# VectorE's output step moved behind the row minimum, mask halves in heads four and five, and three GpSimd drains in the expert blocks

**Trace summary.** One profiled execution on the slowest core, in us unless ns is written; L12 is line 12 of the kernel. 1 busy time (PEld: TensorE's weight loads), 2 busy tenths in 40 slices (PEclk: granted clock), 3 DMA queues, 4 the chain that ended last, 5 costly groups with the idle time before them and its releaser, 6 DMA issues. The chain is left out here.

```text
span 831.1 us, 24525 instructions
## 1 busy us (share of the span) xinstructions
PE 784.5 (94%) x8886; PEld 688.8 (83%) x8886; DVE 671.8 (81%) x1488; ACT 657.0 (79%) x1047; POOL 305.9 (37%) x674
## 2 busy tenths in 40 slices
PE   5799999999999999999999999995899999999992
PEld 4568888888888888888888888874899999999992
DVE  6888888888888888888888888885888788888870
ACT  5489999899889988988998899993466676778750
POOL 6311224244254252342442533323404343354343
PEclk9899999999999999999999999998999999999997
DMA  9931202022021020220220201016635575758621
GB/s 290 257 95 28 46 2 59 21 40 59 2 59 41 20 60 22 39 59 13 49 51 9 59 28 34 27 27 224 215 116 143 154 225 150 231 151 247 193 27 22
DMA packets 54645, 74.76 MB, mean 90 GB/s; under 512 B 4732, under 2 KB 47356, under 8 KB 54524
## 3 DMA queue, kind: packets, MB, share of 16 engines
q1 hardware_dynamic: 45372, 56.34, 21.6%
q0 software_dynamic: 9152, 16.85, 12.1%
HBM read 65.68 MB, written 16.37 MB: 99 GB/s over the span
## 5 line engine op out<-in xcount | busy, mean ns | idle before, releaser
L908 PE MATMUL ps<-ident,scores 128*128 128x128 f32 x2048 | 275.6, 278 | 2.9 <-DVE probsT L821 1.4
L908 PEld LDWEIGHTS ps<-ident,scores 128*128 128x128 f32 x2048 | 227.0, 141 | 53.6 <-ACT probsT L499 20.4
L499 ACT COPY probsT<-ps 128x512 f32<-128x512 f32 x384 | 212.4, 588 | 59.5 <-PE ps L908 59.5
L473 ACT ACTIVATE scores<-scores,row_min 128x2048 f32<-128x2048 f32 x127 | 256.2, 2017 | 1.6 <-DVE row_min L706 1.6
L706 DVE CUSTOM_DVE_ANT_0 scores<-ps,mask,row_min 128x1024 f32<-128x1024 f32 x128 | 164.3, 1284 | 31.2 <-DVE row_min L684 20.8
L684 DVE CUSTOM_DVE_ANT_0 scores<-ps,mask 128x1024 f32<-128x1024 f32 x128 | 156.5, 1223 | 35.9 <-PE ps L891 32.9
L891 PE MATMUL ps<-keysT,queriesT 96*128 96x512 f32 x512 | 156.1, 422 | 5.6 <-issue 2.4
L927 PE MATMUL ps<-probsT,values 128*32 128x128 f32 x4096 | 137.9, 276 | 0.8 <-DVE outT L828 0.8
L927 PEld LDWEIGHTS ps<-probsT,values 128*32 128x32 f32 x4096 | 104.2, 109 | 21.8 <-issue 21.8
L1347 POOL DMA_INDIRECT out<-y_sb,ids x43 | 76.2, 1772 | 117.2 <-ACT y_sb L1407 104.4
L891 PEld LDWEIGHTS ps<-keysT,queriesT 96*128 96x128 f32 x512 | 86.1, 191 | 23.6 <-DVE row_min L706 8.6
(11 more groups left out here) (227 smaller groups left out, 1070.3 us busy)
## 6 DMA issues: line engine op xcount, KB each, us to landing
w_raw<-in_L_ffn_W SPq DMA_DIRECT2D x32, 1024.0 KB, 7.1
mask<-in_adj POOLq DMA_DIRECT2D x16, 512.0 KB, 6.3
slots_x<-probsT SPq DMA_DIRECT2D x16, 260.0 KB, 7.8
x_in_sb<-slots_x SPq DMA_DIRECT2D x16, 260.0 KB, 2.9
scores<-in_L_gnn_x SPq DMA_DIRECT2D x4, 512.0 KB, 7.7
x_q<-in_x SPq DMA_DIRECT2D x16, 128.0 KB, 2.2
probsT<-in_x SPq DMA_DIRECT2D x1, 2048.0 KB, 14.6
values<-in_L_gnn_v SPq DMA_DIRECT2D x1, 2048.0 KB, 18.5
```

Of the source, the lines that this page charges most:

```text
L473: nc.scalar.activation(buf, buf, ACT.Exp, bias=row_min[:, 1, g % 4:g % 4 + 1], scale=-1.0, accum_out=row_sum[:, bass.ds(t * H + g, 1)]).th ...
L499: nc.scalar.copy(probsT[:, g, BPG * grp:BPG * grp + BPG, :], t_ps[grp % 2][:, :].rearrange("p (c n) -> p c n", n=P)).then_inc(act_ev, 1)
L908: last = nc.tensor.transpose(t_ps[grp % 2][:, i * P:i * P + P], scores[:, h % SM, m:m + P], ident[:, :])
```

**Old kernel.**

| what | value |
|---|---|
| median of 3 runs | 833.5 us (832.8 to 835.46) |
| the profiled execution's own time | 832.86 us |
| its span in the profile | 831.1 us |
| TensorE clock granted, share of full speed | 0.983 |

**Reference program.**

```python
# attention, per head of 32 features
scores = jnp.einsum('hnd,hmd->hnm', q, k)             # q = layernorm(x) * SCALE
scores = jnp.where(adj > 0, scores, NEG_FILL)         # adj is 2048 x 2048
attn = jax.nn.softmax(scores, axis=-1)
x = x + jnp.einsum('hnm,hmd->hnd', attn, vv)          # heads side by side
# experts, on layernorm(x)
w, idx = jax.lax.top_k(xf @ Wg + bg, 2)
w = jax.nn.softmax(w, axis=1)
for e in range(16):
    h = jax.nn.gelu(xf @ W1[e] + b1[e], approximate=False)
    out = out + combine[:, e:e + 1] * (h @ W2[e] + b2[e])
x = x + out
```

**Patch.** In a tile's last head (h = 7), VectorE's output step of the tile before (the reciprocal of the row sums, the multiplication, the copy of the ranks) moves from between the two halves of the row minimum to behind the second half and behind the copy of the third group. The mask's halves for the next tile are made after heads three and four (counted from zero) instead of three and six. GpSimd gets a drain after it has read the row numbers of blocks 2, 8 and 14.

```diff
                         op0=ALU.add, op1=ALU.min, accum_out=row_min[:, 0, h % 4:h % 4 + 1]).then_inc(first_min, 1)
-                if phase != FIRST and h == 7:
-                    dve.wait_ge(exp_done, H * it)
-                    wait(dve, att_ready, it - 1)
-                    nc.vector.reciprocal(r_den[:, :], row_sum[:, bass.ds((it - 1) * H, H)]).then_inc(den_ready, 1)
-                    dve.wait_ge(den_ready, it)
-                    dve.wait_ge(o_tr, it)
-                    wait(dve, x1_ready, it - 1)
-                    nc.vector.tensor_tensor(att[:, :].rearrange("p (h d) -> p h d", d=DH),
-                                            a_ps[:, 0:D].rearrange("p (h d) -> p h d", d=DH),
-                                            r_den[:, :].unsqueeze(2).to_broadcast([P, H, DH]), ALU.mult).then_inc(att_ready, 1)
-                    if to_route(it) is not None:
-                        copy_ranks(to_route(it))
                 route_step_at(it, h, 0)
...
                     copy_group(t, g, 2)
+                if phase != FIRST and h == 7:
...
+                    if to_route(it) is not None:
+                        copy_ranks(to_route(it))
                 route_step_at(it, h, 1)
-                if phase in (FIRST, MID) and h in (3, 6):
-                    mask_half(it + 1, h // 6, 1 - odd)
+                if phase in (FIRST, MID) and h in (3, 4):
+                    mask_half(it + 1, h - 3, 1 - odd)
...
             read_meta(s, s % 2, loads_to(s))
+            if s in (2, 8, 14):
+                nc.gpsimd.drain()
```

More of the change, by code:

```diff
@@ L724, in tile @@
                     copy_group(t, g, 2)
+                if phase != FIRST and h == 7:
+                    dve.wait_ge(exp_done, H * it)
+                    wait(dve, att_ready, it - 1)
+                    nc.vector.reciprocal(r_den[:, :], row_sum[:, bass.ds((it - 1) * H, H)]).then_inc(den_ready, 1)
+                    dve.wait_ge(den_ready, it)
+                    dve.wait_ge(o_tr, it)
+                    wait(dve, x1_ready, it - 1)
+                    nc.vector.tensor_tensor(att[:, :].rearrange("p (h d) -> p h d", d=DH),
+                                            a_ps[:, 0:D].rearrange("p (h d) -> p h d", d=DH),
+                                            r_den[:, :].unsqueeze(2).to_broadcast([P, H, DH]), ALU.mult).then_inc(att_ready, 1)
+                    if to_route(it) is not None:
+                        copy_ranks(to_route(it))
                 route_step_at(it, h, 1)
-                if phase in (FIRST, MID) and h in (3, 6):
-                    mask_half(it + 1, h // 6, 1 - odd)
+                if phase in (FIRST, MID) and h in (3, 4):
+                    mask_half(it + 1, h - 3, 1 - odd)
                 if phase != FIRST and h in (1, 5):
```

**Predicted.** The prediction took TensorE to set the pace in the attention stage, with short holes. From 833.5 us it took 6 for the closed wait, added 1 given back and took 0.5 for the final drain: 828 us, range 824 to 832.5.

**Effect.** Run time went down by 1.2%.

The kernel after takes 823.46 us (median of 4 runs, 823.2 to 823.57), against 833.18 us before. The ratio is 0.9877 with a 95% interval of 0.9859 to 0.9895, so 8.7 to 11.7 us are gone. The profiled execution took 823.2 us, with a span of 821.5 us and a granted clock of 0.979.

A forecast was written before the change was run, and what follows sets the result against it.

The forecast's parts named there:

- A wait of 0.44 us per tile for the second half of the row minimum would close: Attention tile's last head: TensorE's wait before the second half of the next scores closes, some 6 us over all tiles.
- the late start of the next tile: Next tile's first head: the moved block comes before L684, giving back about 0.1 us per tile, 1 us in all.
- The tile's output reaches GpSimd 2 us later: Attention tiles: GpSimd gets the output about 2 us later, off the path, since it waits up to 8.1 us further on.
- The mask half moved to an earlier head: Attention tiles: making the mask half at an earlier head neither adds nor removes work; no time was counted for it.
- The drains would hide in GpSimd's idle time: Expert blocks: the added drains cost GpSimd something, but its 4.74 us idle before a block's scatter should hide them.
- a final drain that may be part of the last 8.5 us: Program's end: earlier drains may shorten a final drain there; 0.5 us counted, between nothing and some 2 us.
- Slower, if the moved step landed whole on the next tile's first head: Next tile's first head: TensorE waits 0.75 us in each of 14 tiles instead of 0.44, giving 838 us; slower 0.10.

**Why the prediction was right in direction and too small.**

The forecast was 828 us, with a range of 824 to 832.5; the kernel takes 823.46 us. The main cause of the outcome is twofold: GpSimd's drain at the program's end, 5.88 us before and 0.55 us after, and TensorE's wait in each tile's last head, whose removal shortens the scores by 5.4 us.

- *A wait of 0.44 us per tile for the second half of the row minimum would close, worth about 6 us, of which 1 us would be given back by the late start of the next tile.* Right: behind the first 60 us TensorE had waited there 13 times, 5.6 us in all, and no such wait is left. From the first to the last scores the kernel takes 518.1 us for 523.5, net 5.4 us for the forecast 5, so less was given back than allowed for. With the output step moved alone they take 518.6 us, and the time is 0.9960 of before (0.9945 to 0.9975).
- *The tile's output reaches GpSimd 2 us later, which is off the path because GpSimd waits up to 8.1 us further on.* Right inside the loop, though it was another wait that took up the delay: the one of up to 8.1 us stayed 104.7 us in 13 tiles, and the one ahead of it, for another of VectorE's routing values, shrank from 40.1 to 4.2 us. Wrong for the last tile, which the sum left out: there the late output holds back a scatter, GpSimd waits for it to land, VectorE waits 1.00 us for GpSimd and then runs beside it. The stretch from the last scores to the first scatter of the experts grows by 1.8 us. With the last tile's step put back into its old place the last routing scatter came 30.2 us after the last scores again, for 31.9 us. The time of that kernel, 823.15 us, is no lower than that of the kernel after: its traced run lost 0.7 us in a longer wait for the experts' rows and 1.4 us while TensorE's clock was granted at its lower level at the start of the expert blocks.
- *The mask half moved to an earlier head neither adds nor removes work.* True, and it is worth little: moved alone it shortens the wait from 0.44 to 0.33 us per tile, and the time is 0.9990 of before (0.9978 to 1.0002), which can't be told from no change. With the output step gone from between the halves there is no wait left for it to shorten.
- *The drains would hide in GpSimd's idle time, and a final drain that may be part of the last 8.5 us would get shorter by some 0.5 us, between nothing and 2.* The mechanism was right, the size was not: this is the step that failed. The final drain shrinks by 5.33 us, and with the three drains alone the kernel takes 828.23 us for 833.7 us. The 8.5 us behind the last scatter were taken as mostly fixed, although the trace of before has a row for each of their parts: from 821.0 us, where the last scatter starts, some 3.7 us until GpSimd sees it landed at 824.7, then 5.88 us of drain. With that drain counted as gone the sum would have been 833.5 - 6 + 1 - 5.3 = 823.2 us. That this is so close to the measured 823.46 us is luck: the 1.8 us lost at the handover are missing from it, and small gains that are missing too (0.4 us more in the tiles, 0.5 between the experts' scatters, 0.3 at the start) make up for most of them.
- *Slower, if the moved step landed whole on the next tile's first head.* It did not: VectorE's first half of the row minimum in the next tile (L684) starts right behind the step, but TensorE transposes queries (L873) there before it makes the next scores, and no wait appears.

The parts agree with the whole: the drains alone (0.9936), the output step alone (0.9960) and the mask alone (0.9990) multiply to 0.989, and the kernel after has 0.9877 (0.9859 to 0.9895).

What the drains save is the cost of what was left over, not a price paid once by the first of them: with the drain of block 2 alone, the final one took 3.33 us for the 40 DMAs issued since. The four drains of the kernel after take 9.15 us together, more than the 5.88 us of the one before; the gain is that three of them stand where GpSimd would be idle. Two smaller things stay open. The half microsecond between the first and the last scatter of the experts goes with the drains (the gap ahead of the last block's first scatter is 1.04 us without a drain and 0.51 us in the kernels with one), but no run shows why. And putting the last tile's step back removed the time lost at the handover from the handover, but not from the time of the kernel.

**What to carry to other kernels.**

A small step between two halves of what the bottleneck waits for can cost its delay in every round; the row to look for is the bottleneck's own wait, and whoever moves the step must look at the last round by itself, where the slack of the loop isn't there. A stretch at the end of a program is to be taken apart by its rows, the sequencers' among them, before it is called fixed. Where GpSimd issues many DMAs and a drain of several us stands at the end, drains in its idle time are worth a try: here they took 8.6 us where nothing waited for them, and the end was 5.3 us shorter.

**What the runs showed of the hardware that was not expected.**

GpSimd's drain has a price that grows with the DMAs it has issued since the drain before. At the end of the program it took 0.55 us for 6, 3.33 us for 40 and 5.88 us for all 91 (16 masks, 32 routing scatters, 43 expert scatters). The drains in between, less the part in which GpSimd was still at its copies ahead of them, took 1.38 us for 16, 1.55 us for 18 and 4.27 us for 51.

What the price counts is open. It is 0.08 to 0.09 us per DMA for five of the six drains, but 0.065 us for the 91; and the 51 and the 40, drained one after the other, cost 7.6 us, where the same 91 at once cost 5.88. By packets of GpSimd's DMA queue the three drains at the program's end agree (864, 4944 and 9152 packets, 0.64, 0.67 and 0.64 ns each), but the drain of block 2, with 4208 packets, comes to 1.01 ns each.

The Trainium skill's page "VectorE: DVE Perf Modes" (The DRAIN you can't avoid) gives the boilerplate drains ahead of and behind a program as about 12 ns on all five engines. Whether the drains at the end of this program are of that kind no run shows, since the profile puts them on a line of the kernel; four engines' took 7 to 80 ns there in the kernel before, GpSimd's 5875 ns.
